# The first group normalised by VectorE, the casts dealt out over the groups, and the gates moved

**Profile.** How to read it: one execution, slowest core, us unless ns; L and a number is a source line. 1 busy time by engine, 2 the same in 40 slices (tenths; PEclk the granted TensorE clock), 3 DMA queues, 4 the chain that set the end, 5 groups by cost and what they waited for, 6 DMA issues and landing times.

```text
span 354.8 us, 9147 instructions
## 1 busy us (share of the span) xinstructions
PE 340.7 (96%) x2498; PEld 297.2 (84%) x2498; DVE 318.8 (90%) x629; ACT 272.5 (77%) x767; POOL 210.4 (59%) x231
## 2 busy tenths in 40 slices
PE   8999968999999999999999999999999899999995
PEld 3788524699999999999999899999998687778885
DVE  3998899799999999999899899998987799998665
ACT  3887957966988888888687878778985987777751
POOL 3899201853343666766676768777877268884110
PEclk9999989999999999999999999999999999999999
DMA  6866295345353545554555644565452002221112
GB/s 190 237 187 188 82 427 188 107 143 140 98 164 113 173 140 161 148 165 128 178 153 147 172 148 145 158 174 150 132 136 76 17 7 54 60 62 30 30 31 59
DMA packets 45520, 46.98 MB, mean 132 GB/s; under 512 B 6928, under 2 KB 33712, under 8 KB 45216
## 3 DMA queue, kind: packets, MB, share of 16 engines
q1 hardware_dynamic: 40288, 36.88, 33.8%
q0 software_dynamic: 4320, 8.86, 9.5%
q10 hardware_dynamic: 864, 0.67, 0.7%
HBM read 32.88 MB, written 13.50 MB: 131 GB/s over the span
## 4 chain that ended last, share of the span: by engine, by line
PE 86%; DVE 7%; ACT 2%; DMA 2%; issue 2%; POOL 0%; DVEq 0%; POOLq 0%
PE banks L546 18%; PE banks L533 18%; PE banks L672 7%; PE banks L673 7%; PE banks L984 3%; PE banks L342 3%; PE banks L311 3%; PE banks L517 3%; PE banks L1013 2%; PE banks L1060 2%; PE banks L1042 2%; PE banks L333 2%; PE banks L1022 2%; PE banks L748 2%; PE banks L994 2%
## 5 line engine op out<-in xcount | busy, mean ns | idle before, releaser
L461 POOL DMA_INDIRECT xg<-xn_rows,slot_tok x71 | 77.9, 1098 | 77.6 <-PE banks L517 41.6
L563 ACT ACTIVATE xT<-banks,b1T 128x128 f32<-128x128 f32 x284 | 81.7, 375 | 18.1 <-PE banks L533 17.8
L478 POOL DMA_INDIRECT qk_exp<-expert_rows,ranki x64 | 74.1, 1158 | 19.1 <-issue 18.8
L546 PE MATMUL banks<-w_sb,xT 128*128 x568 | 79.0, 282 | 0.0
L533 PE MATMUL banks<-xgT,w 128*128 128x128 f32 x568 | 75.4, 276 | 0.1
L546 PEld LDWEIGHTS banks<-w_sb,xT 128*128 128x128 f32 x568 | 69.3, 192 | 0.6
L533 PEld LDWEIGHTS banks<-xgT,w 128*128 128x128 f32 x568 | 69.0, 192 | 0.6 <-issue 0.6
L684 DVE TENSOR_TENSOR cq<-banks,phi 128x360 f32<-128x360 f32 (+1 forms) x96 | 47.3, 548 | 7.1 <-PE banks L673 6.4
L656 DVE TENSOR_TENSOR low<-outer,high 128x1152 fp32r<-128x1152 f32 x32 | 43.5, 1358 | 4.5 <-ACT high L650 4.3
L650 ACT CAST high<-outer 128x1152 fp32r<-128x1152 f32 x32 | 36.9, 1154 | 9.9 <-DVE outer L639 8.6
L693 DVE TENSOR_REDUCE sums<-cq 128x144 f32<-128x1152 f32 x32 | 43.0, 1342 | 0.1
(11 more groups left out here) (206 smaller groups left out, 687.8 us busy)
## 6 DMA issues: line engine op xcount, KB each, us to landing
w<-in_L_ffn_W SPq DMA_DIRECT2D x71, 256.0 KB
expert_rows<-ye SPq DMA_DIRECT2D x71, 64.0 KB
expert_rows<-x_sb SPq DMA_DIRECT2D x2, 2048.0 KB, 9.0
x_sb<-in_L_attn_x SPq DMA_DIRECT2D x8, 256.0 KB, 4.0
xn_rows<-xn SPq DMA_DIRECT2D x8, 256.0 KB, 2.4
w_sb<-in_L_ffn_W SPq DMA_DIRECT2D x8, 256.0 KB, 3.2
out<-outer SPq DMA_DIRECT2D x7, 256.0 KB, 2.4
xg<-xn_rows,slot_tok POOLq DMA_INDIRECT x71
```

Source lines behind the costliest of these rows:

```text
L461: pool.indirect_dma_start(out=xg[n][:, :], out_offset=None, in_=xn_dram, in_offset=bass.IndirectOffsetOnAxis(ap=slot_tok[:, j:j + 1], axis ...
L478: pool.indirect_dma_start(out=y_moe[:, i, k, :], out_offset=None, in_=y_dram, in_offset=bass.IndirectOffsetOnAxis(ap=ranki[:, 0, k, i:i + ...
L546: last = nc.tensor.matmul(y, hidT[p][:, c, :], w2_sb[:, ds(e * NC + c, 1), :], start=False, stop=(c == NC - 1))
L563: last = nc.scalar.activation(hidT[p][:, c, :], slot_bank(j)[:, c * P:(c + 1) * P], ACT.Gelu_apprx_tanh, bias=b1T[:, ds(e * NC + c, 1)])
```

**Old kernel.**

- time, median of 3: 356.3 us (356.16 to 356.3)
- the profiled execution: 356.63 us, span in the trace 354.8 us
- busy: TensorE, VectorE, ScalarE, GpSimd: 340.7, 318.8, 272.5, 210.4 us
- TensorE busy from 8 to 12 us, 12 to 16, 16 to 20, 20 to 36: 3.49 of 4, 4.00 of 4, 3.33 of 4, 16.00 of 16 us
- granted clock of TensorE, 0 to 48 us: 1.00
- granted clock of TensorE, 48 to 56 us: 0.79
- granted clock of TensorE, 56 to 354 us: 1.00
- first gather of tokens issued: 60.49 us

**Reference program.**

```python
x = L0_attn_x                                   # (16, 256, 128) float32
xn = _layernorm(x, axis=-1)
x = x + _L0_attn_ref(xn, Wq, Wk, Wv, Wo) + _L0_ffn_ref(xn, Wg, bg, W1, b1, W2, b2)
xn = _layernorm(x, axis=-1)
x = x + _L1_attn_ref(xn, w_qkv, w_proj, b_proj) + _L1_ffn_ref(xn, W_r, W_k, W_v, mu_r, mu_k)
return x

def _L0_attn_ref(x, Wq, Wk, Wv, Wo):            # 16 heads of 8; causal linear attention
    q, k, v = heads(x @ Wq.T), heads(x @ Wk.T), heads(x @ Wv.T)
    q, k = _rope(q, k)
    q, k = elu(q) + 1.0, elu(k) + 1.0
    def step(carry, qkv):
        K_sum = K_sum + k_t
        KV = KV + k_t[..., :, None] * v_t[..., None, :]
        num = einsum('bhd,bhde->bhe', q_t, KV)
        den = maximum(einsum('bhd,bhd->bh', q_t, K_sum), EPS)
        return ((K_sum, KV), num / den[..., None])
    ...
    return Y @ Wo.T

def _L0_ffn_ref(x, Wg, bg, W1, b1, W2, b2):     # 8 experts, the best 2 of each token
    gate_probs = softmax(x @ Wg + bg, axis=-1)
    _, top_idx = top_k(gate_probs, 2)
    selected = gate_probs * expert_mask
    selected = selected / (selected.sum(-1, keepdims=True) + 1e-08)
    h = gelu(einsum('bsf,efh->bseh', x, W1) + b1)
    expert_out = einsum('bseh,ehf->bsef', h, W2) + b2[None, None]
    return einsum('bsef,bse->bsf', expert_out, selected)
```

**Patch.** Group 0 is normalised by VectorE (`normalise_first`), straight from the mean and the reciprocal deviation, so that GpSimd makes no shift for it, and it is transposed and copied in two halves; the semaphores' targets shift with it. The second part of the constants is loaded by SyncE's queue after the load of group 4, and no longer by ScalarE's queue after the weights. The seven casts that stood in ScalarE's list after group 0 are dealt out over the groups 1 to 4. Queries and keys go through three banks in turn (`qk_bank`) where they went through two, and `counts` moves to another bank. Of the matmuls that keep TensorE warm ahead of the loop, 14 become 4. The gates (six small operations of VectorE) move from behind the two tiles of b = 0 to between the first outer products and the first low halves.

```diff
@@ -285,17 +285,20 @@
         nc.gpsimd.tensor_tensor(ve[n][:, :], mv[n][:, :, 1], eps4[:, :], ALU.add).then_inc(ve_ready[layer], 1)
         pool.wait_ge(ve_ready[layer], g + 1)
         nc.gpsimd.tensor_tensor(rstd[n][:, :], ve[n][:, :], mhalf[:, :], ALU.pow).then_inc(rstd_part[layer], 1)
+        if layer == 0 and g == 0:
+            return
+        n_shift = g + layer
         pool.wait_ge(rstd_part[layer], g + 1)
         nc.gpsimd.tensor_tensor(minus[n][:, :], mv[n][:, :, 0], rstd[n][:, :], ALU.mult).then_inc(shift_part[layer], 1)
-        pool.wait_ge(shift_part[layer], g + 1)
+        pool.wait_ge(shift_part[layer], n_shift)
         nc.gpsimd.tensor_tensor(shift[n][:, :], zero4[:, :], minus[n][:, :], ALU.subtract).then_inc(rstd_ready[layer], 1)
 
     def normalise(act, layer, g, lo=0, hi=GT):
         n = g % NB
-        act.wait_ge(rstd_ready[layer], g + 1)
+        act.wait_ge(rstd_ready[layer], g + layer)
         if g >= NB:
             if layer == 0:
-                act.wait_ge(xT_ps, g - NB + 1)
+                act.wait_ge(xT_ps, g - NB + 2)
                 act.wait_ge(xn_saved[n], g // NB * 16)
             else:
                 act.wait_ge(xT2_ps, g - NB + 1)
@@ -306,15 +309,28 @@
             last.then_inc(xn_ready[layer], 1)
 
 
+    def normalise_first(v):
+        v.wait_ge(rstd_part[0], 1)
+        for k in range(GT):
+            nc.vector.tensor_scalar(xn[0][:, k, :], x_sb[:, k, :], mv[0][:, k, 0:1], rstd[0][:, k:k + 1],
+                                    ALU.subtract, ALU.mult).then_inc(xn_ready[0], 1)
+
     def keep_warm(n, bank=2):
         for _ in range(n):
             nc.tensor.matmul(ps[bank], zeros_bf[:, :], zeros_bf[:, :].unsqueeze(1).broadcast_to([P, 4, P]),
                              start=True, stop=True)
 
+    def xT_first(pe):
+        for h in range(2):
+            for t in range(2):
+                pe.wait_ge(xn_ready[0], 2 * h + t + 1)
+                last = nc.tensor.transpose(ps[h][:, t * P:(t + 1) * P], xn[0][:, 2 * h + t, :], ident)
+            last.then_inc(xT_ps, 1)
+            keep_warm(1)
+
     def xT_tensor(pe, g, p):
-        pe.wait_ge(xn_ready[0], g + 1)
-        if from_(g, 2):
-            pe.wait_ge(xT_ready, g - 1)
+        pe.wait_ge(xn_ready[0], g + GT)
+        pe.wait_ge(xT_ready, max(g, 2))
         for k in range(GT):
             last = nc.tensor.transpose(ps[p][:, k * P:(k + 1) * P], xn[g % NB][:, k, :], ident)
         last.then_inc(xT_ps, 1)
@@ -325,26 +341,38 @@
 
     def values1_tensor(pe, g, p):
 
-        pe.wait_ge(xT_ready, g + 1)
         for h in range(2):
-            if g:
-                pe.wait_ge(v_raw, g * 2 + h - 1)
-            for t in range(2):
-                last = nc.tensor.matmul(ps[6 + h][:, t * NV:(t + 1) * NV], xT[p][:, 2 * h + t, :], w_in[:, 2 * D:NQ],
-                                        start=True, stop=True)
-            last.then_inc(v_ps, 1)
+            values1_half(pe, g, h, p)
+
+    def values1_half(pe, g, h, p):
+        pe.wait_ge(xT_ready, g + 2 if g else h + 1)
+        if g:
+            pe.wait_ge(v_raw, g * 2 + h - 1)
+        for t in range(2):
+            last = nc.tensor.matmul(ps[6 + h][:, t * NV:(t + 1) * NV], xT[p][:, 2 * h + t, :], w_in[:, 2 * D:NQ],
+                                    start=True, stop=True)
+        last.then_inc(v_ps, 1)
+
+    def qk_bank(g, h):
+        return ps[(4, 5, 3)[(2 * g + h) % 3]]
 
     def queries1_tensor(pe, g, h, p):
 
-        if g:
-            pe.wait_ge(rope_ready, g * 2 + h - 1)
+        if g * 2 + h >= 3:
+            pe.wait_ge(rope_ready, g * 2 + h - 2)
         for t in range(2):
-            last = nc.tensor.matmul(ps[4 + h][:, t * 2 * D:(t + 1) * 2 * D], xT[p][:, 2 * h + t, :], w_in[:, 0:2 * D],
+            last = nc.tensor.matmul(qk_bank(g, h)[:, t * 2 * D:(t + 1) * 2 * D], xT[p][:, 2 * h + t, :], w_in[:, 0:2 * D],
                                     start=True, stop=True)
         last.then_inc(qk_ps, 1)
 
+    def xT_first_scalar(act):
+        for h in range(2):
+            act.wait_ge(xT_ps, h + 1)
+            nc.scalar.copy(xT[0][:, 2 * h:2 * h + 2, :].rearrange("p a b -> p (a b)"), ps[h][:, 0:2 * P]
+                           ).then_inc(xT_ready, 1)
+
     def xT_scalar(act, g, p):
-        act.wait_ge(xT_ps, g + 1)
+        act.wait_ge(xT_ps, g + 2)
         if from_(g, 2):
             act.wait_ge(qk_ps, (g - 1) * 2)
         nc.scalar.copy(xT[p][:, :, :].rearrange("p a b -> p (a b)"), ps[p]).then_inc(xT_ready, 1)
@@ -360,7 +388,7 @@
     def rope_products(v, g, h):
 
         v.wait_ge(qk_ps, g * 2 + h + 1)
-        raw = ps[4 + h].rearrange("p (t h d) -> p t h d", t=2, d=DH)
+        raw = qk_bank(g, h).rearrange("p (t h d) -> p t h d", t=2, d=DH)
         for name, a in (("cos", qkv3), ("sin", qk_exp)):
             last = nc.vector.tensor_tensor(a[:, ds(g * GT + 2 * h, 2), 0:2 * D].rearrange("p t (h d) -> p t h d", d=DH),
                                            raw, by_position(name), ALU.mult)
@@ -418,7 +446,7 @@
 
 
 
-    counts = ps[3][:, 0:NPRE]
+    counts = ps[1][:, 0:NPRE]
     tile_ranks = ps[0][:, 0:NT * NE].rearrange("p (a e) -> p a e", e=NE)
 
     def rank_tensor(pe):
@@ -1233,7 +1261,10 @@
             load_x(0)
             load_x(1)
             sp.wait_ge(wts_in, 16 * 4)
-            for g in range(2, NG):
+            for g in range(2, 5):
+                load_x(g)
+            sp.dma_start(cq[:, 0:NCONST - NKEPT], consts[:, NKEPT:]).then_inc(passing_in, 16)
+            for g in range(5, NG):
                 load_x(g)
             for n, w in enumerate((Wo, W_r, W_k, W_v)):
                 sp.dma_start(w_raw[:, 3 + n, :], w).then_inc(w_late_in, 16)
@@ -1246,7 +1277,7 @@
 
             def save(g):
                 n = g % NB
-                sp.wait_ge(xn_ready[0], g + 1)
+                sp.wait_ge(xn_ready[0], g + GT)
                 sp.dma_start(xn_dram.rearrange("(n p) d -> p n d", p=P)[:, g * GT:(g + 1) * GT, :], xn[n][:, :, :]
                              ).then_inc(xn_saved[n], 16)
             def load_w2(e):
@@ -1313,31 +1344,32 @@
             for n, w in enumerate((Wq, Wk, Wv)):
                 act.dma_start(w_raw[:, n, :], w).then_inc(wts_in, 16)
             act.dma_start(w_in[:, 3 * D:NQ], Wg).then_inc(wts_in, 16)
-            act.dma_start(cq[:, 0:NCONST - NKEPT], consts[:, NKEPT:]).then_inc(passing_in, 16)
             act.wait_ge(wT_ps, 1)
             nc.scalar.copy(w_in[:, 0:2 * D], ps[4][:, 0:2 * P])
             nc.scalar.copy(w_in[:, 2 * D:3 * D].rearrange("p (e h) -> p h e", h=H),
                            ps[4][:, 2 * P:3 * P].rearrange("p (h e) -> p h e", e=DH)).then_inc(wT_ready, 1)
-            normalise(act, 0, 0)
-            xT_scalar(act, 0, 0)
+            xT_first_scalar(act)
             normalise(act, 0, 1)
             for g in range(NG):
                 for h in range(2):
                     values1_scalar(act, g, h)
+                if g == 1:
+                    act.wait_ge(passing_in, 16)
+                    nc.scalar.copy(ones_bf[:, :], passing("ones"))
+                    nc.scalar.copy(tri_bf[:, :], passing("tri_excl"))
+                if g == 2:
+                    nc.scalar.copy(tri_r[:, :], passing("tri_incl"))
+                    nc.scalar.copy(ones_r[:, :], passing("ones"))
+                if g == 3:
+                    nc.scalar.copy(token[:, :, :].rearrange("p g n -> p (g n)"), passing("token"))
+                    nc.scalar.copy(row_mat[:, :], const("row_no").broadcast_to([P, P]))
+                if g == 4:
+                    nc.scalar.copy(row_no2[:, :, :], passing("iota").unsqueeze(2).broadcast_to([P, P, 2])
+                                   ).then_inc(small_ready, 1)
                 if g + 1 < NG:
                     xT_scalar(act, g + 1, 1 - g % 2)
                 if g + 2 < NG:
                     normalise(act, 0, g + 2)
-                if g == 0:
-                    act.wait_ge(passing_in, 16)
-                    nc.scalar.copy(ones_bf[:, :], passing("ones"))
-                    nc.scalar.copy(tri_bf[:, :], passing("tri_excl"))
-                    nc.scalar.copy(tri_r[:, :], passing("tri_incl"))
-                    nc.scalar.copy(ones_r[:, :], passing("ones"))
-                    nc.scalar.copy(token[:, :, :].rearrange("p g n -> p (g n)"), passing("token"))
-                    nc.scalar.copy(row_mat[:, :], const("row_no").broadcast_to([P, P]))
-                    nc.scalar.copy(row_no2[:, :, :], passing("iota").unsqueeze(2).broadcast_to([P, P, 2])
-                                   ).then_inc(small_ready, 1)
             exp_relu(act, 0)
             act.wait_ge(w_late_ps, 1)
             nc.scalar.copy(wT[:, 0:3, :].rearrange("p a b -> p (a b)"), ps[0][:, 0:3 * P])
@@ -1452,19 +1484,22 @@
             for n in range(3):
                 last = nc.tensor.transpose(ps[4][:, n * P:(n + 1) * P], w_raw[:, n, :], ident)
             last.then_inc(wT_ps, 1)
-            keep_warm(3)
+            keep_warm(2)
```

(25 more changed lines are left out.)

**Estimate beforehand.** TensorE was taken to set the pace in the front once it runs, behind a chain to the first values, with a serial chain after the front; 356.3 - 2.3 (front) - 0.1 (gates) = 353.9 us, range 353.0 to 355.3.

**After the run.** About level: a run takes 0.46% less time than it did.

| | before | after |
|---|---|---|
| time, median of 11 runs each | 356.3 us (355.65 to 357.54) | 354.48 us (353.51 to 356.43) |
| ratio | | 0.9954, 95% interval 0.994 to 0.9968 |
| the profiled execution, and its span | 356.63 us, 354.8 us | 354.33 us, 352.5 us |
| first values of group 0 | 11.05 us | 8.78 us |
| first values of the groups 1, 2, 7 | 14.22, 18.22, 34.10 us | 12.11, 15.28, 31.31 us |

The kernel became 1.8 us faster by the medians, 1.1 to 2.1 us by the interval of the ratio. The two profiled executions differ by 2.3 us.

A forecast was written before the change was run, and what follows sets the result against it.

The forecast's parts named there:

- Two terms of the sum: Whole kernel: 2.3 us from the front, moved on to the end, and 0.1 us at most from the gates.
- The front, forecast to bring 2.3 us: Normalising, transposing and copying the first groups: 2.6 us earlier by group 2, less 0.3, so about 2.3 at the end.
- 0.3 for a full VectorE: Front: taken off because loads of groups 2 to 4 limit nearly full VectorE, and two casts fill ScalarE's free time.
- 8.7 was forecast: Group 0: transposes and copies in halves put the first values near 8.7 us, 2.3 earlier.
- forecast 12.3: Group 1: starts near 12.3 us, about 1.9 earlier, after GpSimd's shift near 9.3 and ScalarE's tiles and copies.
- forecast 2.6: Group 2: group 1's 1.9 us plus most of the 0.79 returned by dealing out the casts.
- all behind the front, a serial chain, moves as a whole: Routing, gathers and experts: should move together with the front, so about 2.3 us reach the end.
- The gates, the six small operations that were moved: VectorE, 84.03 to 85.53 us: TensorE was the limit at their old place, so moving them gives 0.1 us at most.
- They fit in VectorE's wait as forecast: New place of the gates: their 1.5 us fit in VectorE's 1.77 us wait for ScalarE's first high half.
- The rival, a lower clock in the front: Front: fewer warming matmuls drop TensorE's clock to 1.2 GHz, groups stretch, time 357.5 us; chance of slower 0.06.

**Why the prediction held, and where it was off.**

The change made the kernel 1.8 us faster (356.3 to 354.48, ratio 0.994 to 0.9968); 2.4 was predicted, with a range of 353.0 to 355.3. Two terms of the sum were off in opposite directions, so that the number came nearer than the mechanism did, and that part is luck. The main cause of the result: the front brought 2.6 us to the choice of experts, and 0.8 of them were lost there, because VectorE now made its choice beside GpSimd's last sums.

- **The front, forecast to bring 2.3 us (2.6, less 0.3 for a full VectorE): this held, and it brought a little more.** VectorE normalised the first group from 7.23 to 8.34 us, and the first values stood at 8.78 where 8.7 was forecast. Group 1 began at 12.11 (forecast 12.3), group 2 at 15.28, 2.94 earlier than before (forecast 2.6). Of the 0.3 us taken off, 0.15 was needed: in the second half of group 4, at 24.08, TensorE's next weights waited 0.23 for VectorE. The choice of experts began at 32.99, 2.78 earlier in the traces; 0.21 of that is the first load, which landed earlier in this execution, so that 2.57 is left for the change.
- **The forecast that all behind the front, a serial chain, moves as a whole: this step failed.** It is the main reason why the change brought less. VectorE now makes the choice while GpSimd is still at its rotary sums, the additions that finish the rotation of queries and keys. GpSimd works without a pause from 28 us on, and these sums end at 36.0 us in both kernels: they begin 0.49 earlier, but with VectorE beside them they take 7.85 us instead of 7.43. The profile before had the sign of it: from 20 to 36 us GpSimd was busy for 15.53 of 16. Two steps of the choice that read two tiles in SBUF took 0.93 and 1.38 us instead of 0.42, and 1.3 us of the choice's gain was lost (0.51 and 0.96, less 0.13 that its first step was longer before). With the last of those sums cut to one head of one tile, all steps took 0.42 and the time fell to 353.49, 1.0 below the change. 0.5 of the 1.3 us came back, since TensorE, now early, no longer held up the scan behind the choice. So 2.0 us reached the numbers of the tokens in the traces (1.8 without the load), and 1.74 the first transposition of gathered tokens, behind a gather that landed 0.2 later. With the first group as before (normalised by ScalarE, copied whole, ten more warming matmuls), the choice began 1.7 later but only 0.9 was lost in the time (355.37); with the casts in one run again, 0.6 later and 0.2 lost (354.66).
- **The gates, the six small operations that were moved, forecast at 0.1 us at most: mis-sized, 0.5.** They fit in VectorE's wait as forecast (0.54 of 1.77 us is left). But where they stood they were not free, although TensorE was the limit there. They held back VectorE's next product by 1.5 us, and with it two things that TensorE needed: the banks for the following sum over tokens, which took 0.38 instead of 0.17, and, by way of a cast and a copy of ScalarE's, a transposition some 8 us later, ahead of which it waited 0.28. TensorE counts as busy for 10.00 of 10 us from 80 to 90 all the same: the four matmuls ahead of the sum are given until 87.17 and the sum from 87.11, so that no idle time stands between them. In the changed kernel, in three variants of it with the gates moved, and in the kernel before with the gates alone moved, 0.5 us is gained between the 10th and the 13th expert step; with the change but the gates at their old place it is not, and the time there was 355.22. The kernel before with the gates alone moved took 356.46 us by 356.65, so its times show only 0.2 of the 0.5, within their scatter.
- **The rival, a lower clock in the front, did not come**: with ten warming matmuls fewer, the granted clock was 1.00 from 0 to 36 us, and TensorE's longest wait there, once it had begun, was 0.5 us.

What the traces give in all is 2.3 us (1.74 at the first transposition and 0.5 behind it), and 2.1 without the earlier load. The medians give 1.8. The eleven runs of the kernel before spread over 1.9 us and those of the changed one over 2.9, so these runs can't explain the 0.3 that is left.

**What to carry to other kernels.**

Before adding up what an earlier start brings, look at what the other engines do at the new time: an engine that was done just before the old start is still at work at the new one, and if it shares something with the engine that now starts, part of the gain goes into it. An engine that is busy for nearly all of a stretch doesn't come out of it earlier because the others do, and its share of busy time says so beforehand. In the other direction, a full share of busy time does not exclude waits of 0.2 us between matmuls; compare how long one takes in the chain with its sisters, and see what was released just before it began. Where a change's effect is a few tenths, the distance between the same steps of two traces tells it when the times can't.

**What the runs showed of the hardware.**

VectorE and GpSimd held each other up by whole instructions. GpSimd's last two rotary sums ran from 33.04 to 35.96, the last of them from 34.51. VectorE's step that began at 33.90 ended at 34.83, 0.3 after the first of the two, and the next, begun at 34.87, ended at 36.25, 0.3 after the second, which itself took 1.45 us instead of 1.276. The held steps in the other executions (0.51 to 1.56 us long instead of 0.42) ended so as well, 0.3 after the end of a sum. A reduction with one input took 0.42 in between, and the rotary products, with one input in PSUM, took 0.66 to 0.69 beside the same sums. The Trainium skill says on its page "SBUF — State Buffer", section "Who interferes with whom", that a VectorE instruction with two SBUF inputs contends with a GpSimd instruction that reads SBUF, and that issue order decides who blocks; these traces agree.

Behind TensorE's wait of 3.4 us in the routing, the granted clock fell to 0.50 (1.2 GHz) for 2 to 4 us in five of the seven profiled executions, stayed low for some 3 us longer in one (that with the gates alone moved), and did not fall in another (that with the last sum cut short). The execution with the longer fall was 1.5 us behind at the first transposition, 1.2 of it arisen behind the scan; the one without a fall was 0.6 ahead of what its scan gives. The eleven runs of the change show the same: those with a mean granted clock of 0.989 or 0.99 took 355.84 to 356.43 us, those with 1.0 took 353.51 and 354.08; of the six in between (0.994 or 0.995) five took 354.26 to 354.69 and one 355.7.
